# Cross attention: queries projected next to the value products, one small key subtraction on GpSimd, value tiles among the first key blocks

**Profiler page.** The page is one execution under the profiler, slowest core; times in us unless marked ns, Lnnn a source line. Parts: engine busy times, 40 slices in busy tenths (PEclk is TensorE's granted clock), DMA queues, the critical chain, the costliest instruction groups (busy, mean ns, idle before and its releaser), DMA issues. The chain is left out here.

```text
span 2391.8 us, 30702 instructions
## 1 busy us (share of the span) xinstructions
PE 2122.3 (89%) x10652; PEld 1146.1 (48%) x10652; DVE 1397.1 (58%) x2694; ACT 1034.9 (43%) x1756; POOL 1360.1 (57%) x743
## 2 busy tenths in 40 slices
PE   6999999999696978999999997788989989899896
PEld 3444444444273853444444443345555555555544
DVE  5566666665287645666666671465464654646543
ACT  2344445444374313444444443154445444454441
POOL 1378888889401011789888896366344364443421
PEclk8999999999897989999999998889999999999998
DMA  2000000000300000000000002331011111210101
GB/s 89 1 5 9 6 10 10 10 6 10 121 26 1 27 1 0 1 10 10 10 5 10 10 10 74 113 98 36 18 53 33 47 45 53 54 32 21 36 1 71
DMA packets 55841, 70.60 MB, mean 30 GB/s; under 512 B 19859, under 2 KB 30744, under 8 KB 55448
## 3 DMA queue, kind: packets, MB, share of 16 engines
q1 hardware_dynamic: 52444, 67.20, 9.1%
q10 hardware_dynamic: 3260, 1.64, 0.2%
HBM read 39.32 MB, written 12.58 MB: 22 GB/s over the span
## 5 line engine op out<-in xcount | busy, mean ns | idle before, releaser
L505 POOL TENSOR_TENSOR att_psum_p<-att_probs,att_psum_p 128x1024 f32<-128x1024 f32 (+1 forms) x342 | 810.9, 2371 | 103.6 <-ACT att_probs L548 62.8
L601 DVE TENSOR_REDUCE att_mx<-att_ring 128x1 f32<-128x400 f32 (+1 forms) x1024 | 527.2, 567 | 342.2 <-PE att_ring L672 341.2
L548 ACT ACTIVATE att_probs<-att_st 128x1024 f32<-128x1024 f32 (+1 forms) x416 | 416.9, 1023 | 385.1 <-PE att_st L695 292.6
L713 PE MATMUL att_av<-att_probs,att_v 128*64 128x512 f32 (+1 forms) x1664 | 401.1, 606 | 0.0
L672 PE MATMUL att_ring<-att_k_hi,att_q_hi 64*128 64x400 f32 (+1 forms) x1024 | 270.9, 420 | 52.7 <-DVE att_q_lo L588 28.6
L1807 POOL TENSOR_TENSOR l_raw<-l_raw,l_rden 128x512 f32<-128x512 f32 x128 | 133.2, 1041 | 250.9 <-DVE l_rden L1765 250.9
L672 PEld LDWEIGHTS att_ring<-att_k_hi,att_q_hi 64*128 64x128 f32 x1024 | 139.8, 186 | 249.3 <-DVE att_mx L601 125.0
L695 PE MATMUL att_st<-att_q_hi,att_kd_hi 64*128 64x512 f32 (+1 forms) x832 | 196.9, 427 | 2.2 <-ACT att_v L540 1.4
L713 PEld LDWEIGHTS att_av<-att_probs,att_v 128*64 128x64 f32 (+1 forms) x1664 | 103.1, 137 | 178.4 <-issue 151.7
L695 PE MATMUL att_st<-att_q_lo,att_kd_hi 64*128 64x512 f32 (+1 forms) x832 | 182.0, 396 | 0.0
L1654 ACT ACTIVATE l_raw<-l_raw,l_low 128x256 f32<-128x256 f32 x256 | 127.8, 500 | 123.6 <-DVE l_low L1757 122.3
(11 more groups left out here) (228 smaller groups left out, 3577.6 us busy)
## 6 DMA issues: line engine op xcount, KB each, us to landing
l_t_sin<-l_raw SPq DMA_DIRECT2D x256, 64.0 KB, 2.0
o_scratch<-att_o_sb SPq DMA_DIRECT2D x32, 256.0 KB, 2.4
all_table<-in_c_rotary_dram SPq DMA_DIRECT2D x8, 1024.0 KB, 5.5
fold_o<-o_scratch SPq DMA_DIRECT2D x4, 1024.0 KB, 6.7
out_o<-o_scratch SPq DMA_DIRECT2D x4, 1024.0 KB, 9.7
all_wqkv<-in_L_ffn_wqkv_dram SPq DMA_DIRECT2D x2, 1536.0 KB, 9.7
l_w<-in_L_ffn_w_dram SPq DMA_DIRECT2D x2, 1364.0 KB, 6.7
load_xin<-in_x_dram SPq DMA_DIRECT2D x4, 512.0 KB, 7.1
```

The source lines that it names most:

```text
L505: pool.tensor_tensor(psum_p[0:rows, g % 2, :, :], probs[0:rows, n % PBUFS, :, :], a[0:rows], ALU.add).then_inc(summed, 1)
L548: act.activation(probs[0:rows, n % PBUFS, :, :], st[0:rows, n % 2, :, :], ACT.Exp, scale=DH ** -0.5).then_inc(exped, 1)
L601: dve.reduce_max(mx[:, g % 2, 4 * h + u, t:t + 1], ring[:, (r + h) % RINGS, 0:MCOLS[t][1]], AX.X).then_inc(ring_read, 1)
L713: last = pe.matmul(av[halves[h], :], v[0:rows, kt, cols], probs[0:rows, n % PBUFS, h, :], start=kt == 0, stop=kt == KT - 1)
```

**Starting point.**

| | us |
|---|---|
| median of 3 executions | 2395.17 (2392.23 to 2395.27) |
| the profiled execution: its time | 2393.95 |
| its span in the profile | 2391.8 |
| TensorE busy (PE) | 2122.3, 89% |
| VectorE busy (DVE) | 1397.1, 58% |
| ScalarE busy (ACT) | 1034.9, 43% |
| GpSimd busy (POOL) | 1360.1, 57% |

**Computes.**

```python
def _L0_xattn_ref(x, context, Wq, Wk, Wv, Wo, bo):   # x 1x2048x256 (normed), context 1x1601x192
    q = (x @ Wq).reshape(B, Nq, HEADS, DIM_HEAD)      # 8 heads of 64
    k = (context @ Wk).reshape(B, context.shape[1], HEADS, DIM_HEAD)
    v = (context @ Wv).reshape(B, context.shape[1], HEADS, DIM_HEAD)
    sim = jnp.einsum('bihd,bjhd->bhij', q, k) * SCALE
    attn = jax.nn.softmax(sim, axis=-1)
    out = jnp.einsum('bhij,bjhd->bihd', attn, v)
    return out.reshape(B, Nq, HEADS * DIM_HEAD) @ Wo + bo
```

**Patch.** Three things change in the cross attentions. A query's projection and split, from the third group's on, are taken out of their place between the last key blocks of the group before and put directly ahead of the next `values` step (or ahead of the `invert` in front of it). The subtraction that makes the low part of the last 65 keys' differences goes from VectorE to GpSimd for the second to fourth pair of heads; it waits for the same casts, and for the subtraction before it. And at the start, one value tile pair's first half is put ahead of the third key projection, two more halves ahead of the first maxima; the second query's projection is no longer interleaved with the maxima, and two steps move around it.

```diff
+    v_halves = [("context", 0, n, half) for n in range(VPAIRS) for half in range(2)]
     first = units(0, 4)
     for u in (0, 2):
+        first += v_halves[:u // 2]
         first += [("project", 0, u, 0), ("project", 0, u + 1, 0)]
         for i in (u, u + 1):
             first += [("split", 0, i, 0), ("half", 0, i, 0), ("low", 0, i, 0)]
-    v_halves = [("context", 0, n, half) for n in range(VPAIRS) for half in range(2)]
     m, q = maxima(0), query(1)
-    out = first + spread(v_halves[:10], m[:14]) + q[:1] + m[14:15] + q[1:] + m[15:]
-    out += [("gather", 0, 0, 0)] + v_halves[10:12] + [("turn", 0, 0, 0)] + v_halves[12:]
+    out = first + v_halves[1:3] + spread(v_halves[3:10], m[:14]) + q + v_halves[10:11] + m[14:]
+    out += [("gather", 0, 0, 0)] + v_halves[11:12] + [("turn", 0, 0, 0)] + v_halves[12:]
...
+    queries = [op for op in out if op[0] == "project" and op[2] >= 4 and op[1] * NCH + op[2] - 4 > 1]
+    for op in queries:
+        at = out.index(op)
+        out.remove(op)
+        out.remove(("split",) + op[1:])
+        while out[at][0] != "values":
+            at += 1
+        if out[at - 1][0] == "invert":
+            at -= 1
+        out[at:at] = [op, ("split",) + op[1:]]
...
         def _(pool):
...
+                if kind == "low" and u == 3 and n:
+                    m = KCOLS[u][1]
+                    pool.wait_ge(kd_halved, k_units[op[1:]] + 1)
+                    pool.wait_ge(kd_done, k_units[op[1:]])
+                    pool.tensor_tensor(kd_lo[n % 2][:, k_block(u)], kd[:, 0:m], kd_hi[n % 2][:, k_block(u)].bitcast(F32),
+                                       ALU.subtract).then_inc(kd_done, 1)
...
-                if kind == "low":
+                if kind == "low" and (u < 3 or p == 0):
```

More of the change, by code:

```diff
@@ L490, in _ @@
             pool.memset(ones_r[:, :].bitcast(F32), 1.0).then_inc(consts_set, 1)
-            for kind, n, _, _ in order:
+            for op in order:
+                kind, n, u, _ = op
                 if kind == "scores":
```

**Estimate beforehand.** TensorE was taken as the limit, its idle time as what counts. Queries 22, subtraction (keys) 8 and start 2 us sum to 32 us, cut to 29 for unseen waits: 2366 us predicted, between 2347 and 2388.

**Effect.** Run time went down by 2.2%.

| | before | after |
|---|---|---|
| median, us | 2395.22 | 2341.36 (2338.77 to 2342.68) |
| ratio, 95% interval | | 0.9775 (0.9758 to 0.9792) |
| profiled execution, its span | 2393.95, 2391.8 | 2340.08, 2338.3 |
| PE / DVE / ACT / POOL busy, us | 2122.3 / 1397.1 / 1034.9 / 1360.1 | 2110.3 / 1374.7 / 1034.1 / 1361.9 |

The change saves 53.9 us, 2.2%. The forecast was 29 us, with 2347 us as its lower end: the direction was right, the size too small by almost half.

The account below looks back on a forecast made before the run.

Parts of the forecast that it names:

- TensorE is the limit: In 120 to 300 us TensorE is busy 170.3 of 180 us, VectorE 118.6, GpSimd 151.3; TensorE's idle time counts.
- a query's projection costs a wait of 1.05 us: Both attentions: TensorE stands 1.05 us behind a projection; two value tiles, 1.94 us, cover cast and split at 28 queries.
- The row that the forecast started from, 28.6 us: Both attentions: TensorE waits 28.6 us in 26 waits for the query's low part.
- cut to 22 for waits that might return: Queries: 22 of 28.6 us counted, some wait returning elsewhere with VectorE unfed nearly 3.9 us and reductions crowded behind.
- The subtraction, six times 1.83 us, counted as 8 us: 65-column subtraction, three per attention to GpSimd: each spares TensorE a 1.83 us wait, 11 us, of which 8 counted.
- The start, counted as 2 us: Start of each attention: value tiles move among the first key blocks, 2 us gained for both.
- The last cut, 3 us for waits unseen: Whole sum: 32 us cut to 29 for new waits that the forecast could not see.
- The danger named: GpSimd's late subtraction delays next pair's scores; 1.5 us ring waits at 28 queries cost 42 us; about 2405 us; slower 0.05.

**Why the prediction was right in its direction and wrong in its size.**

The main cause of the 53.9 us, about half of it: TensorE, busy for 95% of the time in the loops over the score tiles of both cross attentions, no longer waits for a bank of the ring, the three PSUM banks that projections and key blocks share, behind a query's projection. With the queries moved alone the two loops became 28.7 us shorter; with only the queries put back into the old place they became 25.6 us longer. The small subtraction gives 17.7 to 19.5 us, the start 8.6 to 9. All three are idle time of TensorE and what its clock lost behind such time: in the first loop the idle time fell from 21.9 to 4.3 us, and the same products took 466.6 us instead of 472.5. The forecast was 29 us: 22 for the queries, 8 for the subtraction, 2 for the start, less 3.

- That TensorE is the limit and that its idle time is what can be won: right. In 120 to 300 us it fell from 9.7 to 2.8 us, and GpSimd took the added work without holding anything up.
- That a query's projection costs a wait of 1.05 us, which two value tiles of 1.94 us would cover: right. 24 of the 28 moved queries had waited so, and the loops gave back 25.6 to 28.7 us; the upper number holds some 3 us of half clock that went as well. With the projection directly behind the value tiles, so without cover, the kernel took 2359.9 us and not 2341.4. The row that the forecast started from, 28.6 us, held 3.5 us of two waits in the starts, which moving the queries did not touch. The forecast then cut to 22 for waits that might return; they didn't, and no row had spoken for so large a cut.
- The subtraction, six times 1.83 us, counted as 8 us: this is the step that failed. It was mis-sized by more than half. With it moved alone the loops became 17.7 us shorter; with it alone put back on VectorE the kernel took 2358.1 us, 16.8 more. The wait itself costs about 2.0 us from start to start, and behind four of the six TensorE ran at half clock, 1.2 and not 2.4 GHz, for a while (granted 0.63 in a stretch of 4 us behind one of them, 1.00 without the wait), which costs another 1.4 to 1.5 us. The forecast took the row of the wait and did not look at the rows behind it. It then cut even that, 11 us, to 8, for which it gave no reason.
- The start, counted as 2 us, failed in the same way: with the order of the start alone put back the kernel took 8.6 us more, and the traces give 5.2 us in the first attention and 3.8 in the second. It was not worked out from rows. The granted clock of 0.85 in the first start was there to be read; at and behind waits of 1.9, 1.0 and 1.75 us (58 to 65 us and 85.5 to 89 us) TensorE ran at half clock. Afterwards it is 0.92, and 3 of the 5 us gained in the first start are the same products done faster.
- The last cut, 3 us for waits unseen: nothing answers to it. With the size of each term from the runs (26 to 29, 18 to 20, 9) the sum is 53 to 58 us.
- The danger named, GpSimd late with the subtraction and VectorE unfed for 3.9 us: did not come. The subtraction took 0.33 us between two additions, and behind 131 us the changed kernel's first loop has no wait of TensorE longer than 0.1 us.

Open: in the loops the parts add up (28.7 us for the queries alone and 17.7 for the subtraction alone, against 46.8 for the change), but the medians of single parts don't (32.7, 22.3 and 8.6 us, against 53.9). The part of the kernel behind the attentions varied by up to 10 us between profiles of kernels that are the same there. TensorE's idle time in it did not, so the clock is where it varied; why is not shown.

**What to carry to other kernels.**

Price a wait of the bottleneck engine by what stands behind it too: compare the start-to-start distance of the same products behind a wait and elsewhere, and read the granted clock there, before taking the idle time as its cost. Where a result needs a cast and a split by two other engines before its bank comes free, put work that needs neither the bank nor these engines right behind it; standing next to such work isn't enough, it has to come after (with the projection behind the value products and not ahead of them, 18.0 of the 25.6 us were lost again). Cut a term of a sum only for a wait that a row shows.

**What the runs showed of the hardware.**

The length of the small subtraction on VectorE has little to do with its 65 columns. GpSimd and VectorE in the kernel before, around the first pair's (GpSimd idle, 60 us) and the second pair's (202 us):

```profile
60.16 0.23 DVE L593 TENSOR_TENSOR att_kd_lo<-att_kd,att_kd_hi 128x65 fp32r<-128x65 f32 x1 [0.32 <-ACT att_kd_hi L535]
...
201.67 1.27 POOL L513 TENSOR_TENSOR att_o_sb<-att_av_sb,att_s_sb 128x512 f32<-128x512 f32 x1
...
202.91 2.36 POOL L505 TENSOR_TENSOR att_psum_p<-att_probs 128x1024 f32<-128x1024 f32 x1
...
205.42 2.38 POOL L505 TENSOR_TENSOR att_psum_p<-att_probs,att_psum_p 128x1024 f32<-128x1024 f32 x1
```

0.23 us beside an idle GpSimd, 3.42 us (201.94 to 205.36) beside a busy one. It began under one GpSimd instruction, sat through all of the next as well, and ended just before the third started. It was so for all six (3.42 to 3.45 us). The subtractions of 512 columns that began in gaps of about 0.8 us between GpSimd's instructions took 0.68 us. Four others of 512 columns also began under a GpSimd instruction; here the first:

```profile
101.93 2.54 DVE L593 TENSOR_TENSOR att_kd_lo<-att_kd,att_kd_hi 128x512 fp32r<-128x512 f32 x1
```

That GpSimd instruction ended at 103.92 and the next began at 104.06 us, a gap of 0.14 us. This subtraction did not sit through the next one but ended 0.55 us behind the first.

The Trainium skill ("SBUF — State Buffer") says in "Who interferes with whom" that a VectorE instruction with two SBUF inputs contends with a GpSimd instruction that reads SBUF, and in "Summary: rules for kernel authors" that the second one to issue blocks until the first finishes. The first statement agrees with 0.23 against 3.42 us. The second agrees with the 2.54 us of 512 columns and falls short for the 3.42 us: here a second GpSimd instruction, which started 0.97 us later than the waiting one and without a gap behind the first, went ahead of it, so the wait went on for another 2.4 us beyond the end of the first, at 202.94 us.

Half clock behind a wait isn't certain: in the kernel before, behind the first such wait of each attention, of the same length, the score products kept their full pace (0.23 us from start to start behind 205.90 us). Which waits it follows changes with the kernel: with the queries moved alone it was the first and the third of each attention, and in the kernel before the second and the third. A wait of 1.56 us for a transfer, at 128 us in the kernel before, was followed by half clock (0.50 granted from 129.9 to 133.3 us); the same wait at 122 us in the changed kernel was not (1.00 from 120 to 140 us).
